# Layer 0's edge pass: the tile number loaded earlier on VectorE and on TensorE

## What was changed

On VectorE the load of unit u's tile number moves from the head of `raise_top(u)`, which runs one turn of the loop later, to a place between `lift(u)` and `measure(u)`. On TensorE the load for unit u + 1 moves from the head of `find(u + 1)`, behind `spread_scores(u)`, to a place between `add_up(u - 2)` and `spread_scores(u)`, so ahead of the wait for the scores. No work on the data is added or removed.

```diff
                 def raise_top(u):
 
-                    tile[u] = load_tile(dve, o, u)
                     old = nodes_of_unit(top, tile[u])
...
                     if u < N:
                         lift(u)
+                        tile[u] = load_tile(dve, o, u)
                         measure(u)
...
-                def find(u):
-
-                    tile = load_tile(pe, o, u)
+                def find(u, tile):
+
                     pe.wait_ge(s["hot_t_ready"], u + 1)
...
-                find(0)
+                find(0, load_tile(pe, o, 0))
                 for u in range(N + 2):
                     if 1 <= u <= N:
                         place(u - 1)
                     if u >= 2:
                         add_up(u - 2)
+                    if u + 1 < N:
+                        tile = load_tile(pe, o, u + 1)
                     if u < N:
                         spread_scores(u)
                     if u + 1 < N:
-                        find(u + 1)
+                        find(u + 1, tile)
                     if u + 2 < N:
                         turn(u + 2)
```

## The program it belongs to

```python
el = feat @ W_src + b_src
er = feat @ W_dst + b_dst
e = jax.nn.leaky_relu(el[src] + er[dst], NEG_SLOPE)
score = e @ attn
smax = jax.ops.segment_max(score, dst, num_segments=N)
ex = jnp.exp(score - smax[dst])
ssum = jax.ops.segment_sum(ex, dst, num_segments=N)
a = ex / ssum[dst]
out = jax.ops.segment_sum(el[src] * a[:, None], dst, num_segments=N)
```

## Where the time went without the edit

| | before |
|---|---|
| time, median of 3 (lowest to highest) | 9504.5 us (9498.88 to 9510.58) |
| profiled execution: time, span | 9501.75 us, 9499.6 us |
| busy over the span: PE, PEld, DVE, ACT, POOL | 64%, 48%, 51%, 21%, 46% |
| layer 0's edge pass, by the first `find` and the last | about 1505 to 2820 us of the span, 220 units |
| its stretch 1900 to 2200 us, 300 us: busy PE, PEld, DVE, ACT, POOL | 290.62, 240.64, 267.18, 156.69, 190.28 us |
| granted TensorE clock in that stretch | 1.00 |

### One profiled run, no edit

One profiled execution on the slowest core, in us unless ns is written; L12 is line 12 of the kernel. 1 busy time (PEld: TensorE's weight loads), 2 busy tenths in 40 slices (PEclk: granted clock), 3 DMA queues, 4 the chain that ended last, 5 costly groups with the idle time before them and its releaser, 6 DMA issues. The chain is left out here.

```text
span 9499.6 us, 92227 instructions
## 1 busy us (share of the span) xinstructions
PE 6037.2 (64%) x26290; PEld 4579.3 (48%) x26290; DVE 4854.0 (51%) x13537; ACT 2032.6 (21%) x5038; POOL 4347.3 (46%) x4412
## 2 busy tenths in 40 slices
PE   0012306999996875555755555553883788886699
PEld 0001105788874443333544433342872677775466
DVE  7773406888884532222343222275114588887433
ACT  0001003555542210000120000022221233333322
POOL 0476775666650047777004777702001577772000
PEclk9998657999997887777777777775996777777799
DMA  0001003333330133333102333301871233331000
GB/s 14 6 2 36 10 2 94 89 90 90 90 80 9 54 114 105 105 105 105 24 12 75 105 105 105 105 7 24 301 272 41 78 97 99 97 98 45 12 14 21
DMA packets 404417, 697.22 MB, mean 73 GB/s; under 512 B 154143, under 2 KB 267784, under 8 KB 403421
## 3 DMA queue, kind: packets, MB, share of 16 engines
q0 software_dynamic: 206848, 480.68, 18.8%
q1 hardware_dynamic: 197076, 210.68, 7.0%
HBM read 631.46 MB, written 59.47 MB: 73 GB/s over the span
## 5 line engine op out<-in xcount | busy, mean ns | idle before, releaser
L641 PE MATMUL sum_sum<-sum_rows,sum_hot 128*125 128x256 f32 x3520 | 1268.3, 524 | 956.4 <-DMA sum_rows<-el_table,dst_order_row 465.9
L658 POOL DMA_INDIRECT att_rows<-el_table,dst_order_row x1520 | 1476.3, 971 | 755.8 <-issue 377.5
L641 PEld LDWEIGHTS sum_sum<-sum_rows,sum_hot 128*125 128x125 f32 x3520 | 868.5, 258 | 1356.2 <-issue 1029.2
L602 POOL DMA_INDIRECT sum_rows<-rel_table,src_order_row x880 | 836.9, 951 | 888.2 <-ACTq L593 620.4
L602 POOL DMA_INDIRECT sum_rows<-el_table,dst_order_row x880 | 835.3, 949 | 806.0 <-ACTq L593 538.3
L554 POOL DMA_INDIRECT dst_order_record<-records,dst_order_row x784 | 835.1, 1065 | 582.0 <-PEq L458 297.3
L624 DVE TENSOR_TENSOR gnn_acc<-gnn_acc,sum_sum 125x256 f32 x440 | 181.4, 412 | 1591.1 <-PE sum_sum L641 1585.7
L800 PE MATMUL att_found<-gnn_to_dst,att_hot_t 125*128 x1760 | 442.5, 395 | 40.9 <-issue 40.3
L824 PE MATMUL att_sum<-att_rows,att_hot 128*125 128x261 f32 x1760 | 443.7, 394 | 0.0
L1140 PE MATMUL att_sum<-att_rows,att_hot 128*125 128x265 f32 x1280 | 421.2, 485 | 2.5 <-DVE att_rows L1031 2.4
L658 POOL DMA_INDIRECT dst_order_record<-el_table,dst_order_row x240 | 240.9, 1004 | 333.8 <-SPq L962 239.2
(11 more groups left out here) (775 smaller groups left out, 12136.3 us busy)
## 6 DMA issues: line engine op xcount, KB each, us to landing
block_w<-in_L_ffn_W_dram SPq DMA_DIRECT2D x112, 512.0 KB, 6.2
block_w<-in_L_ffn_W_dram SPq DMA_DIRECT2D x56, 1024.0 KB
att_rows<-el_table,dst_order_row POOLq DMA_INDIRECT x1520
rel_table<-open_st SPq DMA_DIRECT2D x25, 784.0 KB
sum_rows<-rel_table,src_order_row POOLq DMA_INDIRECT x880, 2.7
sum_rows<-el_table,dst_order_row POOLq DMA_INDIRECT x880, 2.7
dst_order_record<-records,dst_order_row POOLq DMA_INDIRECT x784, 2.3
pairs<-zeros SPq DMA_DIRECT2D x1, 7168.0 KB
```

The costliest lines, as they stand in the source:

```text
L602: nc.gpsimd.indirect_dma_start(rows[l][:, g, :], None, table, bass.IndirectOffsetOnAxis(ap=o["row"][:, k:k + 1], axis=0)).then_inc(s[f"row ...
L641: last = nc.tensor.matmul(slot(u), hot[u % HOTS_S][:, g, :], rows[l][:, g, :], start=(g == 0), stop=(g == G - 1))
L658: nc.gpsimd.indirect_dma_start(rows[l][:, g, 0:width], None, table, bass.IndirectOffsetOnAxis(ap=o["row"][:, k:k + 1], axis=0)).then_inc(s ...
```

## Timing with the edit

The edit saved 0.85% of the run time.

The changed kernel takes 9425.86 us (median of 4, 9419.02 to 9430.08) against 9507.54 us (median of 4, 9498.88 to 9511.13) for the kernel before: a ratio of 0.9915, 95% interval 0.99 to 0.9931, about 82 us by the medians. The profiled executions took 9430.08 and 9501.75 us, spans 9427.9 and 9499.6 us.

What follows compares the result with a forecast made beforehand. The prediction took the pass as bound by TensorE and VectorE at once, on a chain through `find` and `lift`. Saving likeliest 0.19 us in each of 220 units, about 42 us, gave 9504.5 to 9462 us, range 9440 to 9497.

Steps and rivals of the forecast that it cites:

- the gap in front of `find` is the load: Between the spread's transposes and `find`, TensorE's own load of the tile number was claimed to make the gap, 39.6 us over the pass.
- it would vanish behind the sum's matmuls: Moved behind `add_up`, TensorE's load was claimed to cost nothing, since weight loads wait 0.41 us a unit there for scores anyway.
- The feared way to the other side: TensorE's load starts only with `add_up`'s last matmul and delays the spread: 0.15 us a unit, 9537 us; slower by over 0.2%: 0.05.
- What is gained in a unit: Saving in each of 220 units of the pass: 0.18 to 0.25 us, likeliest 0.19, about 42 us in all.
- The 0.18: Idle time of TensorE's matmuls in front of `find`, 39.6 us over 216 units, 0.18 us a unit.
- The other row that the prediction named: Idle time in front of `find` counted by TensorE's weight loads: 79.7 us over 216 units, 0.37 us a unit.
- VectorE caps the gain: With `find` early enough, `lift` directly follows VectorE's copy of the maximum, so the saving is limited to `lift`'s wait.
- the cap is the 0.28 us: VectorE's wait for `find` in front of `lift`, 59.9 us over 217 units, less a small remainder, was claimed as all there is.
- VectorE's own load: VectorE's moved load was claimed worth at most 2.5 us, showing in only 11 units, and hidden under the long `lift`.
- the pass was bound by two engines at once: TensorE and VectorE were both claimed to bind the pass, on the chain scores, spread, `find`, `lift`, `measure` closing in every unit.

## Looking back

### Why the prediction was right in kind and too small in size

The prediction said 9462 us, 42 us less, range 9440 to 9497. Measured were 9425.86 us, 82 us less by the medians and 76 us by the length of the pass's units in the trace.

The main cause is TensorE's load of the tile number between the transposes of the scores and `find`. It occupied TensorE's sequencer after the scores had come, on the chain scores, spread, `find`, `lift`, `measure` that closes on itself in every unit. With that load alone moved the kernel took 9430.6 us against 9499.74 for the kernel before; with VectorE's load alone moved 9499.79 us. `find` came 0.885 us behind the start of the spread before and 0.540 after, and `lift` no longer waits for it. A unit took 5.968 us before and 5.624 after, 0.344 us less in each of 220 units, 76 us.

- That the gap in front of `find` is the load: right. Doing the load twice there made the kernel 135.7 us slower.
- That it would vanish behind the sum's matmuls: right. With the load done twice there the kernel took 9421.9 us, no longer than with one. The sequencer starts on the single load 2.7 us before the spread, while `place` still runs. The feared way to the other side, a load that only starts with the sum's last matmul and delays the spread, did not occur: scores to spread took 0.220 us before and after.
- What is gained in a unit, taken as 0.18 to 0.25 us and likeliest 0.19: this is the term that failed; it measured 0.344. It was too small on TensorE's side and on VectorE's. The 0.18 was the matmuls' idle time in front of `find`, counted from the modelled end of the transposes. But with the load gone `find` starts 0.54 us behind the start of a spread that lasts 0.70, so 0.16 us under the spread's last transposes, and 0.18 + 0.16 = 0.34; the last matmul of `find` even ended 0.444 us earlier. The other row that the prediction named, 0.37 us of idle weight loads, was nearer to that; it was put aside for the smaller one.
- That VectorE caps the gain: right, since `find` is ready about 0.10 us before `lift` starts after the change. That the cap is the 0.28 us that `lift` was idle, less a remainder: too small, for the same reason. `lift` began 0.424 us after the start of the copy before it and 0.091 us after the change, so it gained 0.333 us. The copy counts 0.15 us of busy time, but an operation that waits for nothing starts 0.08 us after the copy's start; the 0.07 us of overlap that the wait cost stand in no idle row.
- That VectorE's own load is worth at most 2.5 us: nearly right. By the trace it is 0.017 us a unit, under 4 us, small but above that bound, and it shows only together with TensorE's: alone, `lift`'s wait took it back.
- That the pass was bound by two engines at once: the chain was, through both. Once the load is out of it VectorE is the limit: one more transpose in each unit left the time at 9425.55 us, one more VectorE operation of 0.28 us raised it to 9476.17. TensorE is close behind: `find` is ready only those 0.10 us early.

### What to carry to other kernels

A load into a register belongs ahead of the last wait in its engine's program, where matmuls handed over earlier still run: one more load cost 0.61 us a unit behind the wait and nothing in front of it. Size such a change by the time from start to start, against the shortest one in the trace, and not by the idle time, which leaves out the overlap that a wait destroys. Do so on the engine that takes over as the limit too: here `find` was ready 0.44 us earlier and a unit kept 0.34. A saving in front of a wait for something else is given back by the wait, so first find which engine's arrival ends it.

### What the hardware showed unexpectedly

One load of a tile number holds TensorE's sequencer for 0.613 us, by which `find` came later when the load was done twice behind the spread, though its three instructions count 0.30, 0.15 and 0.02 us. The Trainium skill, "DMA: Bandwidth & Descriptors", section "Latency and other measured facts", gives `tensor_load` a floor of about 600 ns and does not say what that counts; the 0.613 us agrees with it, the 0.30 us of the load's own record does not. And TensorE, which counts as busy 299.24 of 300 us after the change, had a little room: a further transpose of 0.15 us in each of its 5.62 us units cost nothing. It went into about 0.16 us in which `place` waits for VectorE's raised maximum.
